# A transformer block with a rebuilt data flow: modulation by row vectors, q/k rows stacked by DMA, qkv two sequences ahead

### What does this kernel compute?

```python
mod = swish(c) @ w_mod + b_mod                    # (8, 6*288)
sh_msa, sc_msa, g_msa, sh_mlp, sc_mlp, g_mlp = split(mod, 6, axis=1)
xn = ln(x) * (1 + sc_msa) + sh_msa
q, k, v = heads(xn @ w_qkv + b_qkv)               # (8, 16, 256, 18) each
q, k = ln(q, g_q), ln(k, g_k)                     # over the 18 of a head
attn = softmax(q @ k.T * 18 ** -0.5)
x = x + g_msa * (merge(attn @ v) @ w_proj + b_proj)
xn2 = ln(x) * (1 + sc_mlp) + sh_mlp
h = gelu_tanh(xn2 @ w1 + b1)
x = x + g_mlp * (h @ w2 + b2)
```

### What was edited?

- Modulation: all six rows of mod are computed as rows and stored to DRAM; each sequence loads its shift and scale rows broadcast to 128 partitions, and VectorE applies them before the transposes in two operations a tile. The high/low split comes after the transposes, read from PSUM.
- q/k: the normalised q and k are transposed once, in float32, as 12 tiles of up to 108 rows a sequence, then split into high and low from PSUM into qk_parts. 24 DMA transfers a sequence copy these rows into the 54-row stacks (qkT). The gain is a per-partition factor.
- qkv: two products of 432 columns instead of three of 288, for sequence p+2 in pass p, with three buffers of v.
- o: transposed in float32 in 6 tiles and split afterwards, instead of 10 tiles of the split parts.
- b2: multiplied by the gate once, loaded as a row, and added to x2 by VectorE, in place of 2 matmuls a sequence.
- The low parts of w_proj, w1 and w2 are formed later, on VectorE. The host passes the weights in the layout that the kernel loads (fewer, larger transfers).

```diff
@@ SyncE
+            def stack(n):
+                sp.wait_ge(s_qkl, BLOCKS * n + BLOCKS)
+                sp.wait_ge(s_score, UNITS * n)
+                slots = qkT[:, :, :, :].bitcast(F32).rearrange("p c u n -> p (c u) n")
+                parts = qk_parts[:, :, :, :].bitcast(F32).rearrange("p a b n -> p (a b) n")
+                for r, slot, part, count in ((0, 0, Q_HI, BLOCKS), (0, SLOTS, K_HI, BLOCKS),
+                                             (1, 0, Q_LO, 2 * BLOCKS), (2, 0, Q_HI, 2 * BLOCKS)):
+                    for h in range(BLOCK_HEADS):
+                        at, first = HALF * (h % 2) + HD * r, slot + h // 2
+                        sp.dma_start(slots[at:at + HD, first:first + BLOCKS * (count - 1) + 1:BLOCKS, :],
+                                     parts[HD * h:HD * (h + 1), part * BLOCKS:part * BLOCKS + count, :]).then_inc(s_stk, 16)
@@ SyncE, pass p
...
+                if p + 1 < SEQS:
+                    stack(p + 1)
+                    load_residual(p + 1)
+                    load_scale(1, p + 1)
+                    load_gated_b2(p + 1)
@@ TensorE
-            def stack_transpose(q, n):
...
-                    for k in range(4):
-                        u = 4 * i + k
-                        last = nc.tensor.transpose(
-                            psum[:, 6 + c, k * P:(k + 1) * P].bitcast(F32R),
-                            qk_stack[:, t, c, 2 * u:2 * u + 2, :].rearrange("p h r -> p (h r)"), ident_r[:, :])
+            def qk_transpose(n, i):
+                if i == 0:
+                    pe.wait_ge(s_qkn, n + 1)
+                parts = ((0, 0), (0, 1)) if i == 0 else ((1, 0), (1, 1)) if i == 1 else ((0, 2), (1, 2))
+                for at, (c, b) in enumerate(parts):
+                    rows = LAST_ROWS if b == BLOCKS - 1 else BROWS
+                    for t in range(TILES):
+                        col = c * H + b * BROWS
+                        last = nc.tensor.transpose(psum[0:rows, 6 + i % 2, at * SEQ + t * P:at * SEQ + (t + 1) * P],
+                                                   qk_norm[n % 2][:, t, col:col + rows], ident[:, :])
+                last.then_inc(s_qkT, 1)
@@ TensorE, pass p (m = p - 1)
+                pe.wait_ge(s_stk, STACKED * (p + 1))
...
+                scores(p, 0)
+                scores(p, 1)
+                if older:
+                    down(p - 2, MU - 1)
...
+                if mlp:
+                    down(m, 1)
+                if more:
+                    pe.wait_ge(s_qkl, BLOCKS * (p + 1) + 1)
+                    qk_transpose(p + 1, 2)
+                if mlp:
+                    up(m, 3)
+                    down(m, 2)
+                if p + 3 < SEQS:
+                    pe.wait_ge(s_xs[0], p + 4)
+                ln_transpose(1, p)
+                if mlp:
+                    up(m, 4)
+                    down(m, 3)
@@ ScalarE, pass p
...
+                if mlp:
+                    gelu(m, 3)
+                if more:
+                    qk_high(p + 1, 2)
+                ln_high(1, p)
@@ VectorE, pass p
...
+                if mlp:
+                    split_hidden(m, 3)
+                if more:
+                    qk_low(p + 1, 2)
+                ln_low(1, p)
```

More of the change, by code:

```diff
@@ L78, in dit_block @@
         w_hi = sb("w_hi", [P, 2, W_ALL], F32R)
+        with nc.sbuf_tensor("raw_main", [P, 2, W_ALL], F32) as raw_main:
+            pass
         w_lo = sb("w_lo", [P, 2, W_ALL], F32R)
@@ L81, in dit_block @@
         w2_hi = sb("w2_hi", [P, FT, H], F32R)
+        with nc.sbuf_tensor("raw_w2", [P, FT, H], F32) as raw_w2:
+            pass
         w2_lo = sb("w2_lo", [P, FT, H], F32R)
[L83 to L88, removed]
@@ L126, in dit_block @@
-        kT = sb("kT", [P, UNITS, SEQ], F32R)
-        v_ext = sb("v_ext", [P, TILES, NH, VW])
+        with nc.sbuf_tensor("raw_mod", [KM + 1, 3, NMOD], F32) as raw_mod:
+            pass
+        hidden = sb("hidden", [P, 2, 2 * SEQ])
         hid_hi = sb("hid_hi", [P, 2, 2 * SEQ], F32R)
         hid_lo = sb("hid_lo", [P, 2, 2 * SEQ], F32R)
+        x2 = [sb(f"x2_{i}", [P, TILES, H]) for i in range(2)]
+        x_res = sb("x_res", [P, TILES, H])
+        y = sb("y", [P, TILES, H])
+        with nc.sbuf_tensor("raw_tail", [STACK, W_ALL], F32) as raw_tail:
+            pass
@@ new lines, in dit_block @@
+        attn = sb("attn", [P, GROUPS, SEQ])
+        o_norm = sb("o_norm", [P, TILES, H])
+        o_hi = sb("o_hi", [P, 2, SEQ], F32R)
+        o_lo = sb("o_lo", [P, 2, SEQ], F32R)
+        with nc.sbuf_tensor("mod_rows", [SEQS, ROWS, H], F32) as mod_rows:
+            pass
+        prob = sb("prob", [P, 4, 4 * SEQ])
+        o_tail = sb("o_tail", [STACK, SEQ], F32R)
+        x_ln = [sb(f"x_ln_{i}", [P, TILES, H]) for i in range(2)]
+        both = ("qkv", "mlp")
+        z = [sb(f"z_{n}", [P, TILES, H]) for n in both]
@@ L187, in dit_block @@
[L187 to L192, removed]
+            return 6 if u == 1 else 2 if u % 2 == 0 else 0
@@ new lines, in qkv_bank @@
+        def qkv_bank(n, t):
+            return 0 if n < 2 and t == 1 else 6
+        s_ident0, s_ident, s_const = sem("identity_zeroed"), sem("identity_ready"), sem("constants_made")
+        s_ones, s_rows1 = sem("silu_row_set"), sem("stack_rows_set")
+        s_vz, s_qkz = sem("v_padding_set"), sem("stack_shift_rows_set")
+        s_cond, s_g = sem("cond_loaded"), sem("gains_loaded")
+        s_mod1, s_mod2, s_b2 = sem("w_mod_msa_loaded"), sem("w_mod_rest_loaded"), sem("b2_loaded")
+        s_raw = {n: sem(f"{n}_loaded") for n in ("qkv", "proj", "w1")}
@@ new lines, in dit_block @@
+        s_w2raw = sem("w2_loaded")
+        s_tail0 = sem("bias_rows_zeroed")
+        s_sums, s_means, s_centred = sem("col_sums_done"), sem("col_means_done"), sem("w_qkv_centred")
+        s_hi = {n: sem(f"{n}_rounded") for n in ("qkv", "proj", "w1")}
+        s_w = {n: sem(f"{n}_split") for n in ("qkv", "proj", "w1")}
+        s_w2hi, s_w2 = sem("w2_rounded"), sem("w2_split")
+        s_tanh, s_sig, s_silu = sem("tanh_done"), sem("sigmoid_done"), sem("silu_ready")
+        s_bcmm, s_rowmm = sem("first_rows_product"), sem("mod_rows_product")
@@ L227, in dit_block @@
         block = ctx.enter_context(nc.Block())
[L229 to L246, removed]
+        weight_cols = {"qkv": slice(W_QKV, W_QKV + 3 * H), "proj": slice(W_PROJ, W_PROJ + H), "w1": slice(W_1, W_1 + MLP)}
@@ L280, in _ @@
+            sp.wait_ge(s_stored, 32)
+            load_scale(0, 2)
+            load_x(3)
+            stack(0)
+            load_scale(0, 3)
+            load_x(4)
+            for w in (s_w["proj"], s_w["w1"], s_hi["w1"], s_hi["proj"], s_mod2):
+                sp.wait_ge(w, 1)
+            load_residual(0)
+            load_scale(1, 0)
+            load_gate2(0)
+            load_gated_b2(0)
             sp.wait_ge(s_flag, 1)
             needs_shift = sp.value_load(flag[0:1, 0:1], min_val=0, max_val=1)
-            for s in (s_wproj, s_w1, s_w1tail, s_w2):
-                sp.wait_ge(s, 1)
@@ new lines, in _ @@
+            last.then_inc(s_vz, 1)
+            for c in range(2):
+                last = nc.gpsimd.memset(qkT[:, c, :, :].bitcast(F32), float(c))
+            last.then_inc(s_qkz, 1)
+            pool.wait_ge(s_qkz, 1)
+            nc.gpsimd.memset(qk_parts[HALF:BROWS, :, BLOCKS - 1, :].bitcast(F32), 0.0).then_inc(s_qkz, 1)
+            def ln_power(which, n):
+                pool.wait_ge(s_var[which], n + 1)
+                nc.gpsimd.tensor_tensor(ln_rstd[which][:, :], ln_var[which][:, :], minus_half[:, :],
+                                        ALU.pow).then_inc(s_rstd[which], 1)
@@ L424, in ln_transpose, with mod_rows_product, dense @@
-            def ln_transpose(which, n, j):
+                    last = nc.tensor.matmul(dst, lhs(k, rows), raw_mod[0:rows, k, kind * H:(kind + 1) * H],
+                                            start=(k == 0), stop=(k == 2))
+                return last
+            def mod_rows_product(kind, bank):
+                return mod_product(psum[0:SEQS, bank, 0:H], lambda k, rows: silu[0:rows, k, :], kind)
+            def dense(dst, hi, lo, tail, cols, act_moves):
+                terms = [(hi(0), w_hi[:, 0, cols]), (hi(1), w_hi[:, 1, cols]),
+                         (hi(0), w_lo[:, 0, cols]), (hi(1), w_lo[:, 1, cols]),
+                         (lo(0), w_hi[:, 0, cols]), (lo(1), w_hi[:, 1, cols]),
+                         (tail, w_tail[:, cols])]
+                for n, (a, w) in enumerate(terms):
+                    lhsT, rhs = (w, a) if act_moves else (a, w)
+                    last = nc.tensor.matmul(dst, lhsT, rhs, start=(n == 0), stop=(n == len(terms) - 1))
+                return last
@@ L431, in ln_transpose, with qkv @@
                 last.then_inc(s_zT[which], 1)
-            def qkv(q, t, parts=(2, 0, 1)):
-                pe.wait_ge(s_xs[0], 3 * q + 3)
+            def qkv(n, t, half):
                 tok = slice(t * P, (t + 1) * P)
-                for c in parts:
```

(293 more changed lines are left out.)

1099 lines of the change are left out of this document (405 added, 694 removed).

### What did one profiled run look like?

The page is one execution under the profiler, slowest core; times in us unless marked ns, Lnnn a source line. Parts: engine busy times, 40 slices in busy tenths (PEclk is TensorE's granted clock), DMA queues, the critical chain, the costliest instruction groups (busy, mean ns, idle before and its releaser), DMA issues.

```text
span 360.6 us, 7676 instructions
## 1 busy us (share of the span) xinstructions
PE 319.3 (89%) x2796; PEld 281.1 (78%) x2796; DVE 275.6 (76%) x776; ACT 200.9 (56%) x326; POOL 72.6 (20%) x156
## 2 busy tenths in 40 slices
PE   0889169936999999999999999999999999879895
PEld 0878055735699969995999599959996999469895
DVE  7796985677888798879888988898889877546522
ACT  1056238334656765677567747674768476824331
POOL 1026010062007100710072007200720071000000
PEclk9999757985999999999999999999999999998999
DMA  6990002000200120013001300030101010100010
GB/s 171 268 343 21 2 5 79 4 0 22 80 1 3 51 84 3 1 36 99 2 0 31 104 2 1 16 120 2 49 2 52 2 50 2 52 0 2 2 49 33
DMA packets 12522, 16.61 MB, mean 46 GB/s; under 512 B 1489, under 2 KB 11189, under 8 KB 12482
## 3 DMA queue, kind: packets, MB, share of 16 engines
q1 hardware_dynamic: 12482, 16.08, 15.3%
HBM read 13.69 MB, written 2.38 MB: 45 GB/s over the span
## 4 chain that ended last, share of the span: by engine, by line
PE 74%; DVE 8%; issue 6%; SPq 5%; DMA 2%; ACT 2%; POOL 2%; DVEq 0%; ACTq 0%; POOLq 0%
PE psum L245 31%; PE psum L528 16%; PE psum L485 9%; PE psum L472 7%; PE psum L453 5%; PE psum L429 3%; SPq L273 2%; DMA gate<-in_b 2%; PE psum L643 2%; PE psum L498 2%; SPq L265 1%; DVE qk_sum L927 1%; PE psum L524 1%; ACT arena L759 1%; DVE kT L982 1%
## 5 line engine op out<-in xcount | busy, mean ns | idle before, releaser
L759 ACT ACTIVATE arena<-psum 128x1024 f32<-128x1024 f32 x64 | 61.7, 1025 | 8.6 <-PE psum L472 8.1
L366 POOL TENSOR_TENSOR arena<-arena,gain 128x288 f32<-128x288 f32 x16 | 12.2, 760 | 190.1 <-DVE arena L963 190.1
L774 ACT ACTIVATE arena<-psum 128x512 f32<-128x512 f32 (+1 forms) x40 | 22.1, 553 | 49.3 <-PE psum L245 49.1
L1037 DVE TENSOR_TENSOR hid_lo<-arena,hid_hi 128x512 fp32r<-128x512 f32 (+1 forms) x40 | 25.7, 644 | 27.8 <-ACT hid_hi L774 27.8
L453 PE MATMUL psum<-ident_r,qk_stack 128*128 128x128 f32 x256 | 29.8, 264 | 17.6 <-DVE qk_stack L974 11.7
L528 PE MATMUL psum<-w_hi,hid_hi 128*128 128x288 f32 x144 | 44.5, 309 | 0.0
L453 PEld LDWEIGHTS psum<-ident_r,qk_stack 128*128 128x128 f32 x256 | 27.1, 150 | 19.9 <-ACT gate_rows L797 8.1
L528 PE MATMUL psum<-w_lo,hid_hi 128*128 128x288 f32 x144 | 42.5, 295 | 0.0
L528 PE MATMUL psum<-w_hi,hid_lo 128*128 128x288 f32 x144 | 42.4, 295 | 0.0
L485 PE MATMUL psum<-arena,v_ext 128*32 128x256 f32 x512 | 34.9, 391 | 0.4 <-ACT arena L759 0.3
L245 PE MATMUL psum<-xs_hi_mlp,w_hi 128*128 128x256 f32 x144 | 29.6, 287 | 1.6 <-DVE xs_tail_mlp L913 1.6
(11 more groups left out here) (142 smaller groups left out, 794.5 us busy)
## 6 DMA issues: line engine op xcount, KB each, us to landing
x_ln<-in_x SPq DMA_DIRECT2D x8, 288.0 KB, 3.6
arena<-in_x SPq DMA_DIRECT2D x8, 288.0 KB, 3.2
out<-arena SPq DMA_DIRECT2D x8, 288.0 KB, 2.2
arena<-in_w_mod SPq DMA_DIRECT2D x1, 1296.0 KB, 12.2
arena<-in_w SPq DMA_DIRECT2D x1, 1296.0 KB
arena<-in_w SPq DMA_DIRECT2D x1, 1152.0 KB
arena<-gate_scratch SPq DMA_DIRECT2D x8, 144.0 KB, 3.5
gate<-gate_scratch SPq DMA_DIRECT2D x8, 144.0 KB, 3.2
```

The lines of the kernel that those rows point to most:

```text
L366: nc.gpsimd.tensor_tensor(q_gained[:, t, :].rearrange("p (h d) -> p h d", d=HD), qk_norm[:, t, 0:H].rearrange("p (h d) -> p h d", d=HD), g ...
L759: nc.scalar.activation(prob[:, u % 4, :].rearrange("p (c n) -> p c n", c=2), psum[:, score_bank(u):score_bank(u) + 2, :], ACT.Exp).then_in ...
L774: last = nc.scalar.activation(dst[:, i % 2, 0:n], psum[:, hidden_bank[i % 2], 0:n], ACT.Gelu_apprx_tanh)
L1037: nc.vector.tensor_tensor(hid_lo[:, i % 2, 0:n], hidden[:, i % 2, 0:n], hid_hi[:, i % 2, 0:n], ALU.subtract).then_inc(s_hs, 1)
```

### How long did it take before?

| what | before |
|---|---|
| median of 3 runs | 362.7 us |
| the profiled execution's own time | 362.46 us |
| its span, first to last instruction | 360.6 us |
| TensorE (PE) busy | 319.3 us, 89% |
| TensorE weight loads busy | 281.1 us, 78% |
| VectorE (DVE) busy | 275.6 us, 76% |
| ScalarE (ACT) busy | 200.9 us, 56% |
| GpSimd (POOL) busy | 72.6 us, 20% |
| share of PE in the chain that ended last | 74% |
| first scores of pass 0 start at | 53.12 us |
| DMA moved | 16.61 MB, mean 46 GB/s |
| an output store of 288 KB, issue to landing | 2.2 us (median of 8) |

### Did it help?

The edit cost 67.0% of the run time.

The kernel after the change takes 606.28 us, the median of 4 runs (605.76 to 611.24), against 362.42 us before in the same comparison: 1.670 times as long, 95% interval 1.657 to 1.683. The forecast was slower, 440 us with a range up to 466; the direction was right and the time lies far above the range. The profile is of the longest execution, with a span of 609.5 us, against 603.8 to 604.7 us of the others, so differences between two profiles are good to some 5 us.

What follows compares the result with a forecast made beforehand. The prediction took TensorE to bound the middle passes. From 362.7 us it took off 14 for saved work and added 72 for transfer waits and 20 for the clock: 441, stated as 440 us, range 408 to 466.

Steps and rivals of the forecast that it cites:

- a wait for 24 small transfers: Head of each of seven passes: TensorE idle about 10 us until all stacking transfers land, +72 us.
- The remaining work: TensorE work queued behind the last low part of q and k, end of up and down products: about 2.3 us.
- the landing of the last transfer: End of each set of stacking transfers: the last needs some 2 us more after its issue.
- The price of an issue: SyncE queue: three issues took 1.46 us, so the 24 stacking transfers take 10 to 12 us.
- The comparison of 1.99 MB with 271 GB/s: Stacking transfers: moving their bytes would need 7.3 us, less than issuing them.
- the start would come out even: Kernel start: deferring the weight splits, 6.1 us of VectorE, about pays for the first set of transfers.
- The clock: After each new wait TensorE's clock is low, an estimated 3 us a pass, partly behind the exponentials: +20 us.
- The saving on TensorE: Passes: fewer transposes, b2 products and qkv instructions save 2.0 us a pass, 14 us over seven.
- the other side that the prediction named: Transfers run well ahead of use, leaving only the saving and a shorter start: about 344 us; faster by over 2%: 0.07.

### Why the direction was right and the time was wrong

The change costs 249 us of span (360.6 to 609.5), and these parts were measured, each from one profile a side:

| part | us | from |
|---|---|---|
| w_mod (the weights of the modulation) loaded as 97 rows | 71 | first scores at 149.5 us with it, at 78.7 with 96 rows and one row apart |
| 24 stacking transfers, first set | 14 | first scores at 78.7 us, at 64.4 with one transfer a sequence |
| 24 stacking transfers, the passes | 148 | first scores to end 455.5 us, 307.8 with one transfer |
| the rest of the start | 11 | first scores at 64.4 us, 53.1 before the change |
| the rest of the passes | 0 | 307.8 us, 307.5 before the change |
| not assigned | 5 | first scores to end 460.0 us after the change, 455.5 with only the w_mod load cut; no more than executions of one kernel differ by |

**The main cause is that each pass begins with a wait for 24 small transfers, whose issue on the SyncE queue takes 20 us, while TensorE has 2 us of work left.** It was forecast as mechanism: the transfers start when the last low part of q and k is written, and nothing stands between that and the next pass. The remaining work was put at 2.3 us and measured about 2; the landing of the last transfer was put at 2 us and measured 2.5. With one transfer of the 24 left, and the w_mod load cut, the kernel took 374.1 us; with all 24, 540.4. These transfers are 162 of the 249 us.

**The price of an issue was mis-sized.** The prediction took 0.49 us from three loads of 32 rows, hence 10 to 12 us a set and 72 us over seven passes (its own 0.49 us gives 11.7 us a set, a wait of 11.4 us and 80 us). An issue of these transfers took 0.83 us from start to start, 19.9 us a set, and the seven waits ahead of passes 1 to 7 were 146 us (163.8 in all, less 17.8 before pass 0). That is a row of another shape used as a price: the loads had 32 rows of one stretch and came from DRAM, the stacking transfers have 18 rows of three or six stretches and go from SBUF to SBUF. With 16 rows instead of 18 it took 0.64 us from start to start (15.3 us a set, the kernel 574.3 us); with one stretch a row instead of three or six, 0.74 us (17.8 us a set, the kernel 584.8 us). Each takes off a part, and neither alone the 0.34 us on top of 0.49; what the rest of the price hangs on stays open. The comparison of 1.99 MB with 271 GB/s, 7.3 us, was rightly set aside: with the bytes cut by 4.5 a set still took 17.8 us.

**A whole term was missing: the 97-row load.** The prediction said that the start would come out even. The host appended b_mod to the 96 rows of each third of w_mod, to save a transfer, and the loads then ran as on one of 16 DMA engines: share 0.06 at 26 GB/s, an estimated 52 us for the second of them, and the SyncE queue stood for 44 us behind it, with the weights of proj and MLP unissued. Loading the one row apart again brought the time from 606.3 to 540.4 us. Even without this load the start did not come out even: the prediction let the later weight splits pay for the first set of transfers, but that set cost 14 us and the rest of the start 11. The change announced "fewer, larger transfers", and I took that as harmless without asking how the rows divide. The Trainium skill, "DMA: Bandwidth & Descriptors", section "Why a DMA increments its semaphore by 16 and not by 1", has the rule (the largest divisor up to 16 of the slowest dimension), and the trace agrees with it: 97 is prime.

**The clock was priced too high.** The prediction put 20 us on a lower clock after each new wait. The clock did fall, to 0.5 before the scores of a pass. But taking away 23 of the 24 transfers shortened the span by 162.0 us, of which 156.2 were the wait itself. TensorE's busy time fell by 11.1 us, while its other waits grew by about 5, which leaves the 5.8 us in these two profiles. The medians are 166.3 us apart, which would leave 10. So the clock and all else cost about 6 to 10 us over eight waits, near 1 us each and not 3.

**The saving on TensorE was right and worth nothing.** The forecast was 2.0 us a pass for the transposes and the b2 products. With one transfer left a pass held 34.6 us of work against 36.3. But the pass took 36.9 us: TensorE now waits twice for exponentials (0.9 and 0.4 us), for the split of o (0.3) and for the transfer (0.7). Why the exponentials come late was not tested. The kernel before had no idle time in its middle passes. So even the other side that the prediction named, 344 us with free transfers, was out of reach: with nearly free transfers the kernel took 374.1 us.

**The rest of the start** is 11 us, and was read from the trace of the kernel with one transfer a sequence, not isolated. The first qkv product starts 0.8 us later than before (27.34 against 26.58 us). The one for the second sequence stands in front of the transposes of q and k on TensorE, and waits 5.5 us for its split operand (xs). VectorE comes late to that split: it waits 7.5 us for the shift and scale rows, which go to DRAM and come back, and then works on q and k of the first sequence before it.

```profile
35.54 0.95 DVE L799 SCALAR_TENSOR_TENSOR z_qkv<-x_ln,ln_mv_qkv,scale_rows_qkv 128x288 f32<-128x288 f32 x2 [7.48 <-DMA scale_rows_qkv<-mod_scratch]
...
43.01 0.68 DVE L814 TENSOR_TENSOR xs_lo_qkv<-psum,xs_hi_qkv 128x512 fp32r<-128x512 f32 x1
```

```profile
44.27 1.06 PE L363 MATMUL psum<-w_hi,xs_hi_qkv 128*128 128x432 f32 x2 [5.49 <-DVE xs_tail_qkv L818]
```

The transposes of q and k start at 51.8 us; before, they started at 44.7. The other 4 us lie behind them: TensorE waits 4.9 us for the modulated input of the third sequence, whose transposes stand in front of the first scores, and is idle for 2.4 us more, for which the profile names no cause.

### What carries over to other kernels?

Read the price of a transfer's issue from a transfer of the same shape, and multiply it by the count before looking at the bytes: 24 issues of 18 rows cost 20 us here, and still 18 with less than a quarter of the bytes. Choose row counts that divide by 16, above all at the start; one appended row slowed 1.34 MB to 26 GB/s here. Where a stage hands over to the next through many small transfers, set their issue time against the work that the consumer has left at that moment, and consider issuing each as soon as its own part is ready instead of after the last one; no run here tried that.

### What did the runs show of the hardware?

- The issue of a transfer on the SyncE queue took 0.79 us for 18 rows of three or six 1 KB stretches, alike for 54 and 108 KB; 0.70 us for 18 rows of one; 0.60 us for 16 rows; and 0.32 to 0.47 us in the passes for a whole 128-row tile of 288 KB.
- A load of 97 rows ran at 26 GB/s with a DMA share of 0.06, one of 96 rows and one row apart at 213 to 276 GB/s together with the other loads.
- A later, unrelated 9 KB load took 44.38 us to issue behind the slow one, and nothing behind it was issued in that time. With the slow load cut it took 1.00 us.
- After the 20 us without work at the head of a pass the granted clock was 0.5, the 1.2 GHz level, and the first products of 288 columns stood 0.24 us apart instead of 0.13; all that the waits cost beside themselves, the clock included, was about 6 to 10 us of span over eight of them.
